# Second attention of a graph network: one-hots, turned rows and destination terms of the next step's first two groups are made inside the current step

**Profiler page.** The page is one execution under the profiler, slowest core; times in us unless marked ns, Lnnn a source line. Parts: engine busy times, 40 slices in busy tenths (PEclk is TensorE's granted clock), DMA queues, the critical chain, the costliest instruction groups (busy, mean ns, idle before and its releaser), DMA issues. The chain is left out here.

```text
span 2774.6 us, 56679 instructions
## 1 busy us (share of the span) xinstructions
PE 2070.1 (75%) x13133; PEld 1853.1 (67%) x13134; DVE 1570.1 (57%) x4212; ACT 1003.5 (36%) x2846; POOL 1495.9 (54%) x1455
## 2 busy tenths in 40 slices
PE   5323218989376788878877887877707999999997
PEld 4223218988365666666666766666707999999997
DVE  5576535655574666666666556666614554555543
ACT  3233316766241111111111111112505666566664
POOL 2357753434106777777777777775672333333323
PEclk9755559999786888888798778787558999999999
DMA  7312233333354444444444444443642233333331
GB/s 183 88 45 79 78 105 114 111 89 106 117 183 112 112 114 112 112 112 114 111 112 112 110 111 113 111 110 96 187 153 74 48 92 48 71 70 69 70 49 22
DMA packets 203712, 279.35 MB, mean 101 GB/s; under 512 B 74307, under 2 KB 157870, under 8 KB 203430
## 3 DMA queue, kind: packets, MB, share of 16 engines
q0 software_dynamic: 82160, 200.19, 27.3%
q1 hardware_dynamic: 120736, 77.86, 10.6%
q10 hardware_dynamic: 776, 0.89, 0.1%
HBM read 202.11 MB, written 78.46 MB: 101 GB/s over the span
## 5 line engine op out<-in xcount | busy, mean ns | idle before, releaser
L1701 POOL DMA_INDIRECT at_G<-h_as,at_idx x850 | 815.6, 960 | 387.3 <-issue 259.8
L1905 PE MATMUL at_pAgg<-at_G,at_OH 128*128 128x260 f32 x1700 | 551.6, 493 | 132.7 <-DVE at_ACC L1753 93.7
L1905 PEld LDWEIGHTS at_pAgg<-at_G,at_OH 128*128 128x128 f32 x1700 | 414.6, 251 | 234.6 <-DVE at_G L1735 148.4
L1226 POOL DMA_INDIRECT out_dram<-e_ob,e_to x108 | 171.6, 1589 | 400.2 <-DMA out_dram<-e_ob,e_to 192.3
L1845 ACT ACTIVATE at_OT<-at_pTr 128x384 f32<-128x384 f32 (+1 forms) x300 | 125.7, 470 | 667.3 <-PE at_pTr L1890 667.1
L1418 ACT ACTIVATE e_full<-e_pH,g_bias_hidden 128x256 f32<-128x256 f32 x640 | 326.9, 511 | 105.6 <-PE e_pH L1323 86.4
L1499 DVE TENSOR_TENSOR e_hT_low<-e_full,e_hT_high 128x256 fp32r<-128x256 f32 x536 | 259.7, 498 | 108.2 <-ACT e_hT_high L1419 107.2
L1321 PE MATMUL e_pH<-e_xT_high,e_WA_high 128*128 128x256 f32 x1072 | 308.1, 287 | 6.2 <-DVE e_WA_low L1494 3.6
L1322 PE MATMUL e_pH<-e_xT_low,e_WA_high 128*128 128x256 f32 x1072 | 303.0, 283 | 0.0
L1323 PE MATMUL e_pH<-e_xT_high,e_WA_low 128*128 128x256 f32 x1072 | 302.7, 282 | 0.0
L1735 DVE TENSOR_TENSOR at_G<-at_G,at_pIds 128x1536 f32<-128x1536 f32 x150 | 249.8, 1665 | 90.7 <-ACT at_pIds L1852 90.7
(11 more groups left out here) (319 smaller groups left out, 3885.7 us busy)
## 6 DMA issues: line engine op xcount, KB each, us to landing
e_xs<-slot_rows_e SPq DMA_DIRECT2D x55, 261.0 KB
e_xs<-slot_rows_e SPq DMA_DIRECT2D x54, 257.0 KB
at_G<-h_as,at_idx POOLq DMA_INDIRECT x850
b_rows<-expert_out SPq DMA_DIRECT2D x14, 896.0 KB, 7.0
g_raw_first<-in_L_ffn_W_dram POOLq DMA_DIRECT2D x8, 1024.0 KB, 8.3
g_raw_last<-in_L_ffn_W_dram POOLq DMA_DIRECT2D x8, 1024.0 KB, 6.5
xt_ar<-a_og SPq DMA_DIRECT2D x7, 910.0 KB, 4.5
h_as<-b_og SPq DMA_DIRECT2D x7, 910.0 KB
```

The costliest lines, as they stand in the source:

```text
L1226: gp.indirect_dma_start(K.out, at, ob[b][:, s, :], None, bounds_check=NODES - 1, oob_is_err=False, compute_op=ALU.add).then_inc(sent[s], 16)
L1701: gp.indirect_dma_start(G[j][:, c, :], None, K.T1, bass.IndirectOffsetOnAxis(ap=idx[j][:, c:c + 1], axis=0)).then_inc(gathered[j], 16)
L1905: last = nc.tensor.matmul(pAgg[:, 0:DIM + 4], OH[j][:, c, :], G[j][:, c, :], start=(j == 0 and c == 0), stop=(j == NJ - 1 and c == CHUNKS[ ...
```

**Timings so far.**

- median of the timed runs: 2772.86 us (lowest 2772.10)
- profiled execution, its own time: 2776.23 us
- its span: 2774.6 us
- stretch of the second attention: about 850 to 1934 us of the span
- busy in the stretch 850 to 1930 us: PE 880.35, PEld 720.11, DVE 664.60, ACT 188.60, POOL 811.99 us
- granted TensorE clock there: 0.82
- share of the DMA engines there: 0.42

**Computes.**

```
h      = (x @ W).reshape(n, 4, 64)
a_src  = einsum('nhc,hc->nh', h, att_src);  a_dst = einsum('nhc,hc->nh', h, att_dst)
e      = leaky_relu(a_src[src] + a_dst[dst], 0.2)
ex     = exp(e - m[dst])                      # m: a bound for each destination
alpha  = ex / segment_sum(ex, dst)[dst]
out    = relu(segment_sum(alpha * h[src], dst) + bias)
x      = x + out
```

**Patch.** The one-hots of groups 0 and 1 of step s+1 are made in step s, the first before the scores of group 2 and the second after its weighing. TensorE transposes them and makes their destination terms on either side of the aggregation of group 2, and ScalarE copies them there too. So `TI` and `cur` are moved to the next tile in the last step of a tile, after all its destination terms are there. TensorE and ScalarE run one flat loop over the steps, with the last step behind it, and read the last step's number from a new column of `ET`. The semaphore on `cur` and the load of a padding step behind the last one go. The gathers' loop on GpSimd is not touched. Lines of bookkeeping are left out:

```diff
         ch.mark(nc.vector.tensor_tensor(K.ET[0:1, :, 2], inc[0:1, :], row[0:1, :, 1], ALU.subtract))
+        ch.mark(nc.vector.tensor_scalar(K.ET[0:1, :, 3], inc[0:1, :], -1.0, None, ALU.add))
...
                     sp.wait_ge(own_in, sp.snap(t * 16 + 16))
                     sp.sem_inc(passed, 1)
-                n, s0 = tile_steps(sp, TILES - 1)
-                s = sp.snap(s0 + n)
-                slot = sp.snap(s % DEPTH)
-                sp.wait_ge(src_kept[NJ - 1], s + 1)
-                sp.sem_inc(passed, 1)
-                sp.dma_start(edge_src[:, bass.ds(slot, 1), :].rearrange("p o c -> p (o c)"),
-                             K.SRCP[EDGES:EDGES + SE].rearrange("(p c) -> p c", p=P)).then_inc(src_in, 16)
...
-                def first_group(ch, s):
-                    one_hots(s, 0)
-                    one_hots(s, 1)
+                def begin(ch, s, border):
+
                     scores(ch, s, 0)
                     weigh(s, 0)
-
-                def other_groups(ch, s):
+                    border(ch, s)
                     one_hots(s, 2)
                     scores(ch, s, 1)
                     weigh(s, 1)
+
+                def finish(ch, s, ahead):
+
+                    if ahead is not None:
+                        one_hots(ahead, 0)
                     scores(ch, s, 2)
                     weigh(s, 2)
+                    if ahead is not None:
+                        one_hots(ahead, 1)
...
+                def take_tile(ch, t):
+
+                    ch.mark(V.tensor_scalar(TI, TI, float(P), None, ALU.add))
+                    ch.link(V.tensor_copy(cur[:, :], adm[:, bass.ds(t, 1), :].rearrange("p o k -> p (o k)")))
...
+                    begin(ch, s0, own_rows)
                     with v.If(n > 1):
                         with v.Fori(1, n) as g:
                             s = v.snap(s0 + g)
...
-                            first_group(cs, s)
-                            absorb(s)
-                            other_groups(cs, s)
+                            finish(cs, v.snap(s - 1), s)
+                            begin(cs, s, lambda ch, s: absorb(s))
...
+                    s = v.snap(s0 + n - 1)
...
+                    if middle or t < TILES - 1:
+                        v.wait_ge(ad_ready, s * NJ + NJ)
+                        take_tile(cl, v.snap(t + 1) if middle else t + 1)
+                        finish(cl, s, v.snap(s + 1))
+                    else:
+                        finish(cl, s, None)
...
-                with act.Fori(0, total) as s:
+                final = last_step(act)
+                keep_turned(0, 0)
+                keep_turned(0, 1)
+                with act.Fori(0, final) as s:
                     ahead = act.snap(s + 1)
-                    keep_turned(s, 0)
-                    keep_turned(s, 1)
                     exps(s, 0)
                     keep_sources(ahead, 0)
                     keep_turned(s, 2)
                     exps(s, 1)
                     keep_sources(ahead, 1)
+                    keep_turned(ahead, 0)
                     exps(s, 2)
                     keep_sources(ahead, 2)
+                    keep_turned(ahead, 1)
+                exps(final, 0)
+                keep_turned(final, 2)
+                exps(final, 1)
+                exps(final, 2)
...
-                with pe.Fori(0, TILES) as t:
-                    n, s0 = tile_steps(pe, t)
-                    pe.wait_ge(cur_ready, t + 1)
-                    pe.sem_inc(passed, 1)
-                    with pe.Fori(0, n) as g:
-                        s = pe.snap(s0 + g)
-                        turn(s, 0)
-                        turn(s, 1)
-                        destinations(s, 0)
-                        destinations(s, 1)
-                        freed(pe, acc_done, s)
-                        aggregate(s, 0)
-                        turn(s, 2)
-                        destinations(s, 2)
-                        aggregate(s, 1)
-                        aggregate(s, 2)
+                turn(0, 0)
+                turn(0, 1)
+                destinations(0, 0)
+                destinations(0, 1)
+                final = last_step(pe)
+                with pe.Fori(0, final) as s:
+                    ahead = pe.snap(s + 1)
+                    freed(pe, acc_done, s)
+                    aggregate(s, 0)
+                    turn(s, 2)
+                    destinations(s, 2)
+                    aggregate(s, 1)
+                    turn(ahead, 0)
+                    destinations(ahead, 0)
+                    aggregate(s, 2)
+                    turn(ahead, 1)
+                    destinations(ahead, 1)
+                freed(pe, acc_done, final)
+                aggregate(final, 0)
+                turn(final, 2)
+                destinations(final, 2)
+                aggregate(final, 1)
+                aggregate(final, 2)
```

More of the change, by code:

```diff
@@ L168, in gnn_moe @@
         K.LAST = sb("last_pair", [P, 1], I32)
-        K.ET = sb("edge_steps", [1, TILES, 3], I32)
+        K.ET = sb("edge_steps", [1, TILES, 4], I32)
         K.MV = sb("mean_var", [P, TILES, 2])
@@ L1628, in attention @@
         own_used = sem("own_used")
-        cur_ready = sem("cur_ready")
         ad_ready = sem("ad_ready")
@@ L1640, in attention @@
         lifts = (acc_done, ot_ready, *scored, *onehots[0:NJ - 1], *agg_done)
-        START, STEP, END = 2, 3 * NJ, 8
+        STEP, END = 3 * NJ, 8
+        CALM, PER_TILE = 2, 2 + 1 + END
         stats = sb("stats", [P, 6])
@@ L1649, in tile_steps, with last_step @@
             return n, s0
+        def last_step(eng):
+            return eng.value_load(K.ET[0:1, TILES - 1:TILES, 3:4].rearrange("o a b -> o (a b)"), min_val=0, max_val=TILES * MAXSTEPS)
         with nc.Block() as block:
@@ L1792, in maxima, with tile @@
                     v.wait_ge(exs_ready, 1)
-                def tile(t, before):
+                def take_tile(ch, t):
+                    ch.mark(V.tensor_scalar(TI, TI, float(P), None, ALU.add))
+                    ch.link(V.tensor_copy(cur[:, :], adm[:, bass.ds(t, 1), :].rearrange("p o k -> p (o k)")))
+                def tile(t, done):
                     n, s0 = tile_steps(v, t)
[L1797 to L1814, removed]
@@ new lines, in tile, with own_rows @@
+                    middle = not isinstance(t, int)
+                    old = middle or t > 0
+                    ch = Chain(v, chain, CALM + t * PER_TILE + s0 * STEP)
+                    def own_rows(ch, s):
+                        if old:
+                            absorb(s)
+                            finalize(ch, done)
+                        own_t = own[:, bass.ds(v.snap(t % DEPTH) if middle else t % DEPTH, 1), 0:DIM].rearrange("p o c -> p (o c)")
+                        ex_t = exs[:, bass.ds(t, 1), :].rearrange("p o h -> p (o h)")
+                        v.wait_ge(own_in, t * 16 + 16)
+                        V.tensor_tensor(ACC[:, 0:DIM].rearrange("p (h k) -> p h k", h=HEADS),
+                                        own_t.rearrange("p (h k) -> p h k", h=HEADS),
+                                        ex_t.rearrange("p (h o) -> p h o", o=1).to_broadcast([P, HEADS, CH]), ALU.mult).then_inc(own_used, 1)
+                        ch.link(V.tensor_copy(ACC[:, DIM:DIM + 4], ex_t))
+                        v.wait_ge(own_used, t + (1 + DEPTH))
@@ L1815, in tile @@
+                    if not old:
+                        ch.mark(V.memset(rec[:, :], 0.0))
+                        ch.n += END - 1
+                        v.sem_inc(chain, END - 1)
+                        ch.settle()
+                    begin(ch, s0, own_rows)
                     with v.If(n > 1):
@@ L1817, in tile @@
                             s = v.snap(s0 + g)
-                            cs = Chain(v, chain, (t + 1) * START + t * END + s * STEP)
-                            first_group(cs, s)
-                            absorb(s)
-                            other_groups(cs, s)
+                            cs = Chain(v, chain, CALM + t * PER_TILE + (END + 1 + s * STEP - 3))
+                            finish(cs, v.snap(s - 1), s)
+                            begin(cs, s, lambda ch, s: absorb(s))
                             assert cs.n == STEP
+                    s = v.snap(s0 + n - 1)
+                    cl = Chain(v, chain, CALM + t * PER_TILE + (END + 1 + s * STEP + STEP - 3))
+                    if middle or t < TILES - 1:
[4 more added lines that the diff above has]
+                        finish(cl, s, None)
                 v.sem_inc(own_used, DEPTH)
@@ L1829, in _ @@
                 v.wait_ge(bias_ld, 16)
-                tile(0, 0)
-                with v.Fori(1, TILES) as t:
+                take_tile(Chain(v, chain), 0)
+                one_hots(0, 0)
+                one_hots(0, 1)
+                tile(0, None)
+                with v.Fori(1, TILES - 1) as t:
                     tile(t, t - 1)
+                tile(TILES - 1, TILES - 2)
                 n, s0 = tile_steps(v, TILES - 1)
```

(11 more changed lines are left out.)

**Predicted.** GpSimd's gathers were taken to bound the second attention, so savings elsewhere counted nothing; only 0 to 2 us came off the stage's end: 2772.9 - 1 = 2771.9 us, range 2764 to 2779 us.

**Outcome.** New time over old: 1.0061, so slower.

The changed kernel took 2787.13 us, the median of 13 runs (2774.32 to 2799.53), against 2772.1 us before, measured beside it. The ratio is taken over the single runs in the fast state, to which a run of 5999.29 us of the kernel before does not belong, and not over the two medians: 1.0061, 95% interval [1.004, 1.0082]. The change made the kernel a little slower, by about 0.6%. The profiled execution has a span of 2787.9 us, 13.3 us more than before.

What follows compares the result with a forecast made beforehand.

Steps and rivals of the forecast that it cites:

- the gathers on GpSimd set the pace: Second attention: 821 gathers at 1.27 us each, 21.6 us per step of 17, about 1080 us for 50 steps, the whole stage.
- the gain on VectorE: Second attention: scores of group 0 lose a 2.86 us wait per step, 158.6 us in all, becoming longer waits for rows.
- the loop of VectorE, TensorE and ScalarE then takes some 20 us against GpSimd's 21.6: Second attention, each step after the change: estimated loop time of the three engines, below the time of GpSimd's gathers.
- the way to a slower end: ScalarE's copies before group 2's exponentials stall the last weighing about 2.5 us; at 22.6 us per step, 50 us more: 2823 us.
- the tail of the range: Whole kernel: slower by over 2%, given a chance of 0.03.
- no gather waits for a group's buffer to come free: Second attention, GpSimd: a quicker aggregation lets no gather start earlier; only 2.4 of 253.7 us idle ended with another engine.

**Why the prediction was wrong.**

The main cause of the 0.6%: the change put ScalarE's copies of the next step's turned one-hots ahead of the exponentials, and these copies wait for transposes that TensorE does behind its aggregations. Before, group 2 was weighed while TensorE aggregated group 1, and the aggregation of group 2 followed at once; now at least 3.0 us lie between the two in every step. That uses up what the change saves between the last aggregation of a step and the first of the next, at the shortest 6.5 us before and 3.7 after. When ScalarE made the exponentials first, with everything else of the change kept, the time went from 1.0061 to 0.9984 of the kernel before, and the steps took 21.2 to 21.5 us. Where the loss shows is in front of the gathers: 12.1 of the 13.2 us by which the stretch from first to last gather grew are their idle time (274.3 us against 262.2), and their long waits fall in or right behind steps in which the aggregation of group 2 took 4.0 to 4.2 us instead of 2.5, one of them at a granted clock of 0.60 instead of 1.00.

- **Right for most steps: the gathers on GpSimd set the pace, and the gain on VectorE is worth nothing behind them.** One gather in 1.26 us makes 21.4 us for the 17 of a step. The scores' waits for destination terms, 158.6 us, did vanish, and the time did not fall. Most of that time went not into waits for rows, as I had said (20.5 us before, 55.5 after), but into longer waits of the weighing for the exponentials, 87.6 us before and 257.9 after.
- **Wrong: "the loop of VectorE, TensorE and ScalarE then takes some 20 us against GpSimd's 21.6".** That was the term of the sum that was mis-sized. The estimate took the aggregation of group 1 at 2.9 us, from a stretch in which TensorE's granted clock was 1.00, its higher level. In steps with a granted clock of 0.92 the loop does take 20.5 us and is hidden. In a step with 0.72 the aggregations took 5.56, 4.58 and 4.04 us instead of 4.51, 2.90 and 2.46, the step took 24.3 us, others up to 24.9 (up to 23.1 before the change), and gathers waited up to 2.9 us for a buffer. The stretch from first to last gather grew from 1076.8 to 1090.0 us, 13.2 of the 13.3 us by which the two profiled spans differ.
- **Right in kind, wrong in weight: the way to a slower end.** I named this very stall, ScalarE's copies in front of the exponentials of group 2, put it at 2.5 us (1.88 us in a short step, 3.73 in a long one), and priced it at 50 us if every step took 22.6 us. It came in some steps only: 20 of 49 took more than 21.9 us, 13 of 49 before. The same kind of stall in front of the next step's group 0, 3.91 us in a long step, I did not name. I had given it all the tail of the range alone; the upper end, 2779 us, lies below the measured 2787.13 us.
- **Wrong: "no gather waits for a group's buffer to come free".** The idle time in front of the gathers, put down to "issue", is not all GpSimd's own. Before the change ten gathers had already waited 0.41 to 0.92 us in place of 0.30, each until 0.8 us after the last aggregation that read its buffer, and after it eleven waited 0.80 to 2.87 us, until the same moment. With the exponentials first no gather waited more than 0.32 us, and the stretch took 1067.6 us, 9.2 us less than before the change: 3.4 us less idle time in front of the gathers, and 5.8 us because a gather was busy 953 ns on average instead of 959 or 960, for which no run shows a reason.
- **Wrong remedy on the way: more buffers.** With two buffers for each group's rows the kernel took 2816.29 us, a ratio of 1.015. The gathers stopped waiting for buffers and began to wait for indices that ScalarE writes behind the exponentials. So in that run a buffer was not what the loop lacked; a part of its time is its own, because the engines formed addresses by register.
- **Open.** That TensorE's lower clock is needed for the loss is not shown by a run that changes the clock alone. It rests on steps of one trace with the same matmuls (20.5 us at a granted clock of 0.92, 24.3 us at 0.72), on the place of the waits, and on a run with about half the columns in the aggregation, where the clock fell to 0.56 and most steps took 23.3 us. The lower clock alone does not lose the time: with the exponentials first group 2's aggregation took 3.8 us or more in 11 of 50 steps, as often as after the change, and no gather waited. Which of the two moved copies costs more, group 0's or group 1's, was not separated by a run; the shortest time between the aggregations of groups 1 and 2 fell by 0.3 us with the exponentials first, that before the next step's first aggregation by 1.0 us.

**What to carry to other kernels.**

Work made ahead must not stand in front of work that is due: in an engine that takes its queue in order, a copy for the next step placed before an exponential of this step makes this step wait for whatever the copy waits for. When an engine paces a loop with a few per cent to spare, size the loops beside it at the lower TensorE clock too, from the slowest steps of the trace and not from one good step (here 24.9 us and 20.5 us). And before an engine is called saturated, compare its own longest idle time with its usual one (0.9 against 0.3 us before the change): waits on semaphores can hide under "issue".

**What was not expected of the hardware.**

Less work on TensorE made the kernel slower. With 132 instead of 260 columns in nearly all aggregation matmuls, the mean granted clock between 860 and 1900 us fell from 0.86 to 0.56 in the changed kernel; between the levels of 2.4 GHz (1.00) and 1.2 GHz (0.50) that is the lower one for most of the time. Six transposes that had nothing cut took 1.49 us instead of 0.82, steps took mostly 23.3 us, and the time rose from 2787.13 to 2824.88 us. In the kernel before the same cut took the clock from 0.82 to 0.68, but there the time did not rise: 2767.45 us, a ratio of 0.9973. The Trainium skill, "TensorE: Matmul & The Clock Gate", Part 1, says that "the default state is throttled, and activity releases the throttle"; this pair of runs agrees, 0.86 with the whole aggregation and 0.56 with about half of its columns.
